# Scatter loop of a graph kernel: window ranges packed in one load, loops of five tiles, sums on other engines, transfers split in 112 and 13 partitions

**Profile.** How to read it: one execution, slowest core, us unless ns; L and a number is a source line. 1 busy time by engine, 2 the same in 40 slices (tenths; PEclk the granted TensorE clock), 3 DMA queues, 4 the chain that set the end, 5 groups by cost and what they waited for, 6 DMA issues and landing times.

```text
span 1309.1 us, 19993 instructions
## 1 busy us (share of the span) xinstructions
PE 1117.8 (85%) x7185; PEld 757.1 (58%) x7186; DVE 540.6 (41%) x1434; ACT 347.6 (27%) x881; POOL 83.4 (6%) x130
## 2 busy tenths in 40 slices
PE   2766679988999863999998659998979998988896
PEld 1456564465877651555554347777557777565652
DVE  7565565343555431111111035444325544376430
ACT  1000012012555430222222125554115555011320
POOL 5100000000000032001000050000000000000000
PEclk9897789998999975999999969999989999998898
DMA  7500004010100046940199671000111000000000
GB/s 198 141 1 1 1 1 193 32 57 17 31 26 3 1 185 244 388 177 19 60 401 398 244 271 43 25 9 2 64 73 41 25 9 2 33 1 0 1 1 39
DMA packets 18415, 113.06 MB, mean 86 GB/s; under 512 B 4718, under 2 KB 6245, under 8 KB 14135
## 3 DMA queue, kind: packets, MB, share of 16 engines
q1 hardware_dynamic: 12718, 100.95, 20.3%
q0 software_dynamic: 5632, 11.23, 3.3%
HBM read 103.04 MB, written 9.11 MB: 86 GB/s over the span
## 4 chain that ended last, share of the span: by engine, by line
PE 74%; DVE 8%; DMA 7%; issue 4%; ACT 3%; DVEq 3%; POOL 1%; SPq 0%; POOLq 0%; ACTq 0%
PE psum L514 11%; PE psum L669 8%; PE psum L819 7%; PE psum L800 7%; PE psum L692 5%; PE psum L526 5%; PE psum L723 5%; PE psum L674 4%; PE psum L705 4%; PE psum L581 4%; PE psum L878 3%; PE psum L900 3%; DMA arena<-in_moe_b 2%; PE psum L502 1%; DVE arena L1183 1%
## 5 line engine op out<-in xcount | busy, mean ns | idle before, releaser
L514 PE MATMUL psum<-arena 128*125 128x512 f32 x320 | 142.2, 605 | 2.6 <-ACT arena L913 2.0
L581 PE MATMUL psum<-arena 125*128 x975 | 85.6, 260 | 44.5 <-DVE arena L1183 41.4
L971 ACT ACTIVATE arena<-arena,small 125x625 f32<-125x625 f32 x120 | 97.0, 809 | 90.5 <-DVE small L1312 90.5
L669 PE MATMUL psum<-arena 128*128 128x313 f32 (+1 forms) x384 | 112.2, 443 | 8.5 <-DMA arena<-in_att 7.2
L800 PE MATMUL psum<-arena 128*64 128x512 f32 x448 | 101.7, 607 | 7.4 <-DMA arena<-in_moeW 6.0
L514 PEld LDWEIGHTS psum<-arena 128*125 128x125 f32 x320 | 60.9, 192 | 80.7 <-issue 74.9
L581 PEld LDWEIGHTS psum<-arena 125*128 125x128 bf16 x975 | 74.2, 119 | 54.5 <-issue 52.2
L819 PE MATMUL psum<-arena 128*64 128x256 f32 x896 | 99.8, 381 | 3.7 <-DMA arena<-in_moe_b 3.7
L1029 ACT ACTIVATE arena<-psum,cols 128x64 f32<-128x64 f32 x224 | 47.3, 361 | 198.6 <-PE psum L806 198.6
L669 PEld LDWEIGHTS psum<-arena 128*128 128x128 f32 x384 | 72.2, 194 | 37.9 <-issue 9.7
L1183 DVE TENSOR_SCALAR arena<-arena 125x628 bf16<-125x628 f16 x195 | 66.9, 382 | 63.3 <-issue 28.0
(11 more groups left out here) (242 smaller groups left out, 1335.6 us busy)
## 6 DMA issues: line engine op xcount, KB each, us to landing
arena<-in_moeW SPq DMA_DIRECT2D x16, 4096.0 KB, 17.7
arena<-in_att SPq DMA_DIRECT2D x36, 256.0 KB, 2.8
arena<-in_l1W SPq DMA_DIRECT2D x2, 2048.0 KB, 15.7
rows<-in_rows SPq DMA_DIRECT2D x1, 2500.0 KB
token_rows<-arena POOLq DMA_DIRECT2D x19, 128.0 KB, 10.5
expert_rows<-arena POOLq DMA_DIRECT2D x17, 128.0 KB, 10.0
arena<-token_rows POOLq DMA_DIRECT2D x16, 128.0 KB, 8.3
arena<-in_gnnWo SPq DMA_DIRECT2D x2, 1024.0 KB, 6.2
```

The lines of the kernel that those rows point to most:

```text
L514: mm = pe.matmul(bank(b, NP, D), srcT[:, k, c * NP:(c + 1) * NP], ring[n % 2][:, k, :], start=(k == 0), stop=(k == KC - 1))
L581: mm = pe.matmul(psum[:, o + c * P:o + (c + 1) * P], one_src[:, s, c * NP:c * NP + P], hot_dst[:, bass.ds(e * P, P)], start=False, stop=False,
L669: mm = pe.matmul(bank(b, P, width), aw[:, w, k, :], srcT[:, k, o:o + width], start=(k == 0), stop=(k == KC - 1))
L971: act.activation(Sx[u % 3][h], Sx[u % 3][h], ACT.Exp, bias=small[0:NP, 80 + n:81 + n], scale=-1.0, accum_out=small[0:NP, 120 + n:121 + n]) ...
```

**Timings so far.**

- time, median of 3: 1304.39 us
- profiled execution, its own time: 1310.6 us
- its span: 1309.1 us
- mean granted TensorE clock: 0.929
- TensorE busy: 1117.8 us (85%)
- VectorE busy: 540.6 us (41%)
- ScalarE busy: 347.6 us (27%)
- GpSimd busy: 83.4 us (6%)

**Task.**

```python
edge_index = jnp.stack([src, dst])            # 20000 edges, sorted by dst; 625 nodes, 512 features
xn = _layernorm(x, axis=-1)
hp = xn @ weight                              # L0_gnn
msgs = hp[src] * edge_weight[:, None]
agg = segment_sum(msgs, dst, num_segments=625)
x = x + relu(agg) + L0_mix(xn)                # linear attention
x = x + L0_ffn(layernorm(x))                  # attention, then one of 8 experts a node
xn = _layernorm(x, axis=-1)
x = x + L1_gnn(xn, edge_index) + L1_mix(xn)   # masked attention over the edges, two layers
x = x + L1_ffn(layernorm(x))
```

**Change tried.** A window's first tile, number of loops and running total are packed in one integer, and each engine loads all 20 of them once, ahead of the loop; the fields are taken apart with shifts and masks of registers. A loop handles five tiles with five buffers instead of three. ScalarE copies the three weight parts out of PSUM and GpSimd adds them; VectorE no longer does. The statistics of the first layer norm and its apply are placed between the steps of the range scan, the one-hot of the destinations behind them. Transfers of 125 partitions are split in 112 and 13, some loads wait for the one before, and the result is stored chunk by chunk.

```diff
-GT = 3
+GT = 5
+KG = -(-ET // GT)
 TP = ET + GT - 1
 DW = 32
 NW = -(-N // DW)
-SW = N + GT
+SW = N + 3
...
+SPLIT = [slice(0, 112), slice(112, NP)]
...
-        bounds = take(1, 3, WMIN, dt=I32)
+        bounds = take(1, WMIN, dt=I32)
+        parts = [at(o_T + 2 * KC * N + i * NC * 3 * DW, NP, NC, 3 * DW) for i in range(2)]
...
+        def window_ranges(engine):
+            _, values = nc.values_load_multi_w_load_instructions(bounds[0:1, 0:NW], engines=[engine], min_val=1,
+                                                                 max_val=NW * KG * 16384 + 64 * ET + KG)
+            return values
+
+        def tile_range(eng, packed):
+            return (eng.snap((packed >> 6) & 255, min_val=0, max_val=ET - 1), eng.snap(packed & 63, min_val=1, max_val=KG),
+                    eng.snap(packed >> 14, min_val=0, max_val=(NW - 1) * KG))
...
-            sp.dma_start(xres[:], ins["x"]).then_inc(ld_x, 16)
+            for p in SPLIT:
+                sp.dma_start(xres[p], ins["x"][p]).then_inc(ld_x, 16)
+            sp.wait_ge(ld_x, 32)
             sp.dma_start(ring[0], ins["gnnW"]).then_inc(ld_ring[0], 16)
+            sp.wait_ge(ld_ring[0], 16)
             sp.dma_start(ring[1], ins["mixWq"]).then_inc(ld_ring[1], 16)
             sp.dma_start(cols[:], ins["cols"]).then_inc(ld_const, 16)
-            sp.wait_ge(ld_x, 16)
-            sp.dma_start(rows[:], ins["rows"].partition_broadcast(NP)).then_inc(ld_const, 16)
+            for p in SPLIT:
+                sp.dma_start(rows[p], ins["rows"].partition_broadcast(p.stop - p.start)).then_inc(ld_const, 16)
...
-            sp.wait_ge(x_done, NC)
-            sp.dma_start(out, xres[:]).then_inc(stored, 16)
-            sp.wait_ge(stored, 16)
+            for c in range(NC):
+                sp.wait_ge(x_done, c + 1)
+                for p in SPLIT:
+                    sp.dma_start(out[p, c, :], xres[p, c, :]).then_inc(stored, 16)
+            sp.wait_ge(stored, 32 * NC)
...
-            pool.wait_ge(win_full, NW)
+            for w in range(NW):
+                pool.wait_ge(parts_out, w + 1)
+                n = min(DW, N - DW * w)
+                p3 = parts[w % 2].rearrange("p c (v d) -> p c v d", v=3)
+                pool.tensor_tensor(p3[:, :, 0, 0:n], p3[:, :, 0, 0:n], p3[:, :, 1, 0:n], ALU.add).then_inc(part_sum, 1)
+                pool.wait_ge(part_sum, w + 1)
+                pool.tensor_tensor(WT[:, :, DW * w:DW * w + n], p3[:, :, 0, 0:n], p3[:, :, 2, 0:n],
+                                   ALU.add).then_inc(wt_out, 1)
...
-            for v, spread in enumerate((ident, ident, upper)):
-                mm = pe.matmul(bank(5, 1, WMIN, WMIN * v), w_cols[:, min(v, 1):min(v, 1) + 1], spread[0:NW, 0:WMIN],
-                               start=True, stop=True)
-            mm.then_inc(range_rows, 1)
-            pe.wait_ge(range_ready, 1)
+            pe.matmul(bank(5, NW, WMIN), upper[0:NW, 0:NW], w_loops, start=True, stop=True).then_inc(range_cum, 1)
             rows_to_cols("xnT0", N1, lambda c: pe.wait_ge(ln_out, c + 1))
             stage_out(pe, "xnT0")
+            pe.wait_ge(range_cols, 2)
+            pe.matmul(bank(4, 1, WMIN), w_cols[:, 2:3], ident[0:NW, 0:WMIN],
+                      start=True, stop=True).then_inc(range_rows, 1)
             product_rows("hp", T1, 0)
 
-            def tile_range(w):
-                return (pe.value_load(bounds[0:1, 0, w:w + 1], min_val=0, max_val=ET - 1),
-                        pe.value_load(bounds[0:1, 1, w:w + 1], min_val=1, max_val=-(-ET // GT)),
-                        pe.value_load(bounds[0:1, 2, w:w + 1], min_val=0, max_val=NW * -(-ET // GT)))
+            pe.wait_ge(range_ready, 1)
+            ranges = window_ranges(mybir.EngineType.PE)
...
-            ahead = tile_range(0)
             for w in range(NW):
-                first, k, before = ahead
+                first, k, before = tile_range(pe, ranges[w])
                 o = window_banks(w)
                 if w >= 4:
-                    pe.wait_ge(wt_out, w - 3)
+                    pe.wait_ge(parts_out, w - 3)
                 for q in range(2):
                     mm = pe.matmul(psum[:, o + 512 * q:o + 512 * q + WMIN], zero_bf[:, :], iota_src[:, 0:WMIN],
                                    start=True, stop=False, skip_group_check=True)
                 if w == 0:
                     mm.then_inc(hot_free, GT)
-                if w + 1 < NW:
-                    ahead = tile_range(w + 1)
...
+            pe.wait_ge(cnt_out, NW)
...
+            pe.wait_ge(wt_out, NW)
...
-                act.activation(cntT[:, :, DW * w:DW * w + n],
-                               psum[0:NP, o:o + NC * P].rearrange("p (c v d) -> p c v d", v=4, d=DW)[:, :, 3, 0:n],
-                               ACT.Copy).then_inc(cnt_out, 1)
+                sums = psum[0:NP, o:o + NC * P].rearrange("p (c x) -> p c x", x=P)
+                act.activation(cntT[:, :, DW * w:DW * w + n], sums[:, :, 3 * DW:3 * DW + n], ACT.Copy).then_inc(cnt_out, 1)
+                if w >= 2:
+                    act.wait_ge(wt_out, w - 1)
+                act.activation(parts[w % 2], sums[:, :, 0:3 * DW], ACT.Copy).then_inc(parts_out, 1)
...
-            ve.tensor_tensor(hot_dst4[:, :, 3, :], low.unsqueeze(2).to_broadcast([NP, TP, DW]),
-                             iota_dst.unsqueeze(1).to_broadcast([NP, TP, DW]), ALU.is_equal).then_inc(dst_one, 1)
+            ve.wait_ge(ld_x, 32)
+            for c in range(NC):
+                i_ = chunk_stats(xres, c)
+            link(i_)
+            norm_moments()
...
-            ve.tensor_copy(w_cols[:, 1:2], n_i[:, 1:2]).then_inc(range_cols, 1)
+            ve.tensor_copy(w_loops, n_i[:, 1:2].to_broadcast([NW, WMIN])).then_inc(range_cols, 1)
+            ve.scalar_tensor_tensor(w_cols[:, 1:2], w_cols[:, 0:1], 64.0, n_i[:, 1:2], ALU.mult,
+                                    ALU.add)
+            norm_apply(0, xres, N1)
+            ve.wait_ge(range_cum, 1)
+            ve.scalar_tensor_tensor(w_cols[:, 2:3], bank(5, NW, 1), 16384.0, w_cols[:, 1:2], ALU.mult,
+                                    ALU.add).then_inc(range_cols, 1)
+            ve.tensor_tensor(hot_dst4[:, :, 3, :], low.unsqueeze(2).to_broadcast([NP, TP, DW]),
+                             iota_dst.unsqueeze(1).to_broadcast([NP, TP, DW]), ALU.is_equal).then_inc(dst_one, 1)
             ve.wait_ge(range_rows, 1)
-            ve.tensor_copy(bounds, bank(5, 1, 3 * WMIN).rearrange("p (v w) -> p v w", v=3)).then_inc(range_ready, 1)
-            ve.wait_ge(ld_x, 16)
-            layer_norm(0, xres, N1)
+            ve.tensor_copy(bounds, bank(4, 1, WMIN)).then_inc(range_ready, 1)
             ve.wait_ge(dst_one, 1)
             for v in range(3):
                 ve.tensor_tensor(hot_dst4[:, :, v, :], hot_dst4[:, :, 3, :],
                                  w_part[:, v, :].unsqueeze(2).to_broadcast([NP, TP, DW]), ALU.mult).then_inc(dst_parts, 1)
 
-            def tile_range(w):
-                return (ve.value_load(bounds[0:1, 0, w:w + 1], min_val=0, max_val=ET - 1),
-                        ve.value_load(bounds[0:1, 1, w:w + 1], min_val=1, max_val=-(-ET // GT)),
-                        ve.value_load(bounds[0:1, 2, w:w + 1], min_val=0, max_val=NW * -(-ET // GT)))
-
-            def window_sums(w):
-                ve.wait_ge(cnt_out, w + 1)
-                o, n = 512 * (2 * (w % 4)), min(DW, N - DW * w)
-                parts = psum[0:NP, o:o + NC * P].rearrange("p (c v d) -> p c d v", v=4, d=DW)
-                ve.tensor_reduce(WT[:, :, DW * w:DW * w + n], parts[:, :, 0:n, 0:3], AX, ALU.add).then_inc(wt_out, 1)
-
             ve.wait_ge(range_ready, 1)
-            ahead = tile_range(0)
+            ranges = window_ranges(mybir.EngineType.DVE)
...
+                first, k, before = tile_range(ve, ranges[w])
...
-                if w:
-                    window_sums(w - 1)
-            window_sums(NW - 1)
```

More of the change, by code:

```diff
@@ L177, in build @@
         zero_bf = take(NP, P, dt=BF16)
-        zero_rows_sb = take(TT, D)
+        zero_rows_sb = at(o_D + TP * 2 * DW, TT, D)
         t_lo, t_hi = take(ET // 2, 2), take(ET // 2, 2)
@@ L183, in build @@
         w_cols = take(NW, 3)
+        w_loops = take(NW, WMIN)
         n_i = take(NW, 2, dt=I32)
-        bounds = take(1, 3, WMIN, dt=I32)
+        bounds = take(1, WMIN, dt=I32)
+        parts = [at(o_T + 2 * KC * N + i * NC * 3 * DW, NP, NC, 3 * DW) for i in range(2)]
+        assert o_D + TP * 2 * DW + D <= AR
         assert oa[0] <= o_cnt
@@ L240, in build @@
         unit_full, freed_a, freed_v = sem("unit_full"), sem("freed_a"), sem("freed_v")
-        ld_edges, ld_x, ld_const = sem("ld_edges"), sem("ld_x"), sem("ld_const")
+        ld_edges, ld_const = sem("ld_edges"), sem("ld_const")
+        ld_x = sem("ld_x")
         ld_ring = [sem(f"ld_ring{i}") for i in range(2)]
@@ L249, in build @@
         range_in, range_turned = sem("range_in"), sem("range_turned")
```

(35 more changed lines are left out.)

**Outcome.** New time over old: 0.9745, so faster.

The changed kernel takes 1270.33 us (median of 4 runs, 1268.17 to 1275.91) against 1304.42 us before (4 runs): the ratio is 0.9745, with a 95% interval of 0.9713 to 0.9777. That is 34 us less. The profiled execution of the changed kernel took 1271.0 us with a span of 1269.5 us; that of before took 1310.6 us, 6 us more than its timed median, with a span of 1309.1, so the spans lie 39.6 us apart.

What follows compares the result with a forecast made beforehand. The prediction took the scatter loop, 133.4 us of tiles passing between VectorE and TensorE, to bound the kernel. Its terms summed as 1304.4 - 23 - 6 - 7 = 1268 us, range 1253 to 1288.

Steps and rivals of the forecast that it cites:

- The gaps between windows: Scatter loop: taking register loads and VectorE's sums out saves about 1.8 us in most of 20 windows, some 33 us.
- Five tiles a loop: Scatter loop: 230 tiles instead of 195 cost 14 us; five buffers' shorter pace, about 0.39 us a tile, returns perhaps 5.
- The loop as a whole: Scatter loop from 50.3 to 183.7 us: expected to be 23 us shorter.
- The start: Ahead of the loop: split load of x far shorter, loop starts some 6 us earlier, 20 register loads eating part.
- The case for a slower result: Clock stays low, 35 added tiles cost over 0.5 us each, 20 loads up front take 20 us: 1310 us; slower 0.05.
- The end: Behind the last work, 11.60 us pass with nothing but the store; a fifth remains, 7 us go.
- The sum: Whole kernel: 1304.4 less 23 for the loop, 6 for the start and 7 for the end gives 1268 us.

**Why the time was right and two of its steps were not.**

The main cause of the gain is that nothing is loaded into registers between the 20 windows any more. The loop fell from 133.4 to 99.7 us; with three loads a window put back into the otherwise changed kernel it took 142.1 us and the kernel 1304.8 us, no faster than before (ratio 0.9984, 0.9961 to 1.0008).

- **The gaps between windows: right, and under-sized.** The forecast took 1.8 us a window, 33 us in all, from the one gap of 0.31 us without a load beside gaps of 2.1 us (they run from 1.5 to 2.2 us in the loop's second half). After the change the gaps are 0.4 us. With the loads put back the loop grew by 42.4 us, of which 24.7 us is idle time of TensorE and 17.8 us slower matmuls: the granted clock over the loop is 0.97 without the gaps, 0.83 with them, and was 0.78 before. The forecast saw the low clock in the loop's middle (0.74), but put no gain down for it.
- **Five tiles a loop: wrong sign.** The forecast counted 35 added tiles as 14 us lost and a shorter pace as 5 us back, a loss of 9. With loops of three in the changed kernel the loop took 114.9 us, 15.2 us more than with five. The step that failed is that a round of three would keep its pace of 1.33 us. In the changed code it is 1.73 us in the first window. The fields of the packed value are taken apart inside the loop: the trace has three more register operations a round on each engine, 32 to 45 ns each, and the register operation at the head of the loop takes 153 ns on TensorE where it took 56, and 188 ns on VectorE where it took 70. Together these are at most some 0.46 us, enough for the 0.40 us if all lie on the path; that they do was not tried. A round of five pays the longer hand-off once for five tiles: 2.07 us in the middle of the loop and 2.30 us in the first window, 0.41 and 0.46 us a tile. The forecast had 0.39, and 0.44 was measured before, so in a long window the pace of a tile did not become shorter at all: five tiles make good what the longer hand-off costs.
- **The loop as a whole: 23 us forecast, 33.7 measured.** Step by step: loads and sums out with loops of three, 18.5 us less; five instead of three, 15.2 us less. The sums are no part of it: with them back on VectorE the loop took 99.4 us. The other two steps depend on each other: with five tiles a loop and the loads still between the windows the loop took 142.1 us, 8.8 us more than before, about the loss that the forecast had put down for five tiles; it became a gain only where no loads stood between the windows.
- **The start: wrong.** The loop was to start 6 us earlier, with the up-front register loads eating part of that gain. It started 5.7 us later, at 56.05 us, though x landed sooner and VectorE's products were done at 42.6 us. The step that failed is the price of the 20 loads: the load took 17.4 us on TensorE and 5.7 us of register operations followed. The case for a slower result had named 20 us for it, and just this part of that case came about. The traffic beside it has a part in that: with the stores of zero rows moved behind the loop's start the same load took 4.9 us, the loop started at 46.3 us and the kernel took 1260.9 us, a ratio of 0.9622 instead of 0.9745. Twenty single loads in its place took about 1.2 us each while these stores ran and 0.30 us behind them, and the loop started as late (56.0 us). But the traffic alone does not decide it: with loops of three the load took 5.5 us, and with whole transfers 5.1 us, beside the same stores and DMA engines as busy. What else has to come together for the 17.4 us stays open.
- **The end: right, with a slip in the sum.** Behind the last addition 2.75 us remain of 11.64, about a quarter, and 8.9 us are gone. The forecast's own words, a fifth remaining of 11.60 us, give 9.3 us; it put down 7. With the transfers whole and the store still in chunks 4.37 us remain, so most of this is the store in chunks, beside the last products, and 1.6 us is the split.
- **The sum.** Forecast 23 + 6 + 7 = 36 us; measured within the profiles 33.7 - 5.7 + 8.9, and 2.8 us between the loop and the end that was not forecast, 39.6 us; by the medians 34 us. The time of 1268 us is close to the measured 1270.3 by luck: the loop gained 10.7 us more than was said, and the start came 11.7 us later than was said.

**What to carry to other kernels.**

Where two engines hand small tiles to each other in short loops, look at the idle time between loops before the pace inside them: here some 2 us of register loads a window cost more than these 2 us, since the clock fell with them. Loading all loop bounds once paid here, but look at how long that load takes beside bulk transfers that nothing needs soon, and try moving them: here the load went from 17.4 to 4.9 us, and otherwise a part of the bounds' cost only changes its place. When a packed value replaces several registers, measure the round itself again, and give it enough tiles to pay for its hand-off.

**What the runs showed of the hardware.**

- A register load of one value from on-chip memory took 0.30 us with idle DMA engines and up to 1.37 us beside transfers. One load of 20 values took 4.7 to 4.9 us where the stores were moved and 17.4 to 18.5 us in the changed kernel, but 1.9 and 5.5 us with loops of three beside the same stores. The Trainium skill, page "Runtime: NRT & Kernel Launch", section "Instruction fetch mechanics", states some 200 ns a register even for a bulk load; the registers that the page speaks of are loaded from HBM. Here, from on-chip memory, TensorE's 4.9 us with idle DMA engines are 246 ns a value, not far from it, the 17.4 us beside the stores 868 ns, and the shortest, VectorE's 1.9 us with loops of three, 97 ns.
- While x was loaded, one transfer of 125 partitions kept the DMA engines busy to 0.32, two of 112 and 13 to 0.85.
- TensorE's granted clock over the loop followed the gaps between windows: 0.78 in the kernel before, with gaps of 1.5 to 2.2 us in the loop's second half; 0.97 with gaps of 0.4 us; 0.83 with the register loads put back; 0.98 to 0.99 with the sums back on VectorE, with the stores moved and with loops of three.
